# A graph attention layer on eight cores: constants as columns in one load, earlier maxima, whole tiles to the end, another order of the tail

## The chip, the cores and the metric

One Trainium2 chip, eight cores, one launch of the same program on each. The time is in device microseconds (us) of the slowest core. The kernel before was timed in three runs: 157.29, 158.3 and 158.3 us, median 158.3 us. The cores exchange nothing: each loads its own inputs and stores its own rows of the output.

## The reference

The layer takes 8192 nodes with 128 features (`x`), an 8192 x 8192 matrix of zeros and ones (`adj`), a 128 x 128 weight matrix and four vectors of 128 numbers. All is float32, `adj` is int32. Cut to what is computed:

```python
Wh = h @ W_w.T
e = leaky((Wh @ a1)[:, None] + (Wh @ a2)[None, :])      # slope 0.2
alpha = softmax(where(adj == 0, -1e9, e), axis=1)        # rows without neighbours: 0
agg = alpha @ Wh
elu = where(agg > 0, agg, expm1(agg))
return layer_norm(h + elu) * gamma + beta                # eps 1e-5, over 128 features
```

## The kernel before, in words

Each core owns 1024 rows of the output, as eight **blocks** of 128. It walks over all 8192 nodes as sources, in 64 **tiles** of 128. A tile of `adj`, transposed on the host, is 128 partitions (sources) by 1024 columns (the own rows): 4 KB in each partition, 512 KB. The nodes are rotated on the host so that the own rows are tiles 0 to 7.

*The weights.* With the row's score si and the source's score sj, the exponential of the leaky sum is split in factors. `p` depends on the row alone and lies spread over all partitions in PSUM (`p_one` or `p_two`, 1024 columns). `g` and `q` depend on the source and are one number in each partition. For each tile VectorE (DVE) makes `wgt = min(max(p, g), adj)` in one instruction of 128 x 1024 (`weights`, line 573), and ScalarE (ACT) multiplies the tile of `x` by `q` (`scale_tile`, line 434). `x` has a 129th column that holds `q`, so that one product gives the weighted sum and its denominator.

*The products.* TensorE (PE) takes each tile in eight float32 matmuls, one for each block, with 128 columns of `wgt` as the stationary operand and 129 columns of `x` as the moving one (`product`, line 286). Each shows in the profile as two records of MATMUL. The sums stay in PSUM, in four banks, one for each **part**: blocks 0 to 2, 3 and 4, 5 and 6, and 7.

*Three stages.* The factors need a maximum over the scores sj, and the scores are only there when `x` has been loaded. So the tiles are worked in stages, 0 to 15, 16 to 39 and 40 to 63, each with the maximum over what is known by then, and ACT rescales the sums in PSUM between them (`rescale`, line 420). A maximum takes three steps on two engines: DVE reduces along the free dimension (`part_max`, line 533), PE spreads the result over the partitions with a matmul against the identity (`column_max`, line 290), and DVE reduces again (`whole_max`, line 542). `MAX_AT` says at which tile this happens.

*The loads.* All are issued by SyncE (SP) on one queue, in the order of `loads_of` (line 45): `x` in 16 groups of four tiles, 258 KB each, `adj` in tiles. There are 20 buffers of `adj`; from tile 20 on SP waits until DVE is done with the tile 20 earlier. After tile 40 come the constants (`load_tail`, line 238): the transposed weight matrix, `gamma` and `beta`. The latter two are rows of 512 bytes, read with `partition_broadcast(P)`: each of the 128 partitions gets the same row.

*The end before.* The last twelve tiles are loaded, weighted and multiplied in two **spans** of columns, blocks 0 to 4 first and then blocks 5 to 7 (`load_end`, `end_tile`). Of these twelve, the last six are multiplied block by block (`end_block`), so that a block is complete before the next is begun.

*The tail.* For each part ACT copies the sums out of PSUM (`take_sums`), PE transposes them (`turn`), ACT copies again (`take_turned`), PE multiplies by the weight matrix (`project`), ACT takes the exponential and the positive half (`exponential`, `positive`), and DVE does the rest: the reciprocal of the denominator (`invert`), the sum with `x`, mean and variance, centring with `gamma`, scaling with `beta`. GpSimd (POOL) takes the power -0.5, SP stores. Each engine does its steps in the order in which they are written. Around the span proper, PE also runs matmuls on zeros (`warm`, line 272), whose result nobody reads, in the waits of the beginning.

Of the kernel before, what the change touches and what calls it, by code (L numbers as in the profile page):

```python
# [14 lines left out]
P = 128  # L15
N = 8192
D = 128
ROWS = N // CORES
NT = N // P
# [11 lines left out]
ENDS = 12  # L31
BY_BLOCK = 6
SPANS = [(0, 5), (5, OWN)]
# [7 lines left out]
X_AT = {0: 4, 2: 5, 4: 6, 6: 7, 8: 8, 10: 9, 14: 10, 18: 11, 22: 12, 26: 13, 30: 14, 34: 15}  # L41
# [3 lines left out]
def loads_of():  # L45

    order = [f"x{n}" for n in range(FIRST_GROUPS)] + ["a0"]
    for t in range(1, NT - ENDS):
        if t - 1 in X_AT:
            order.append(f"x{X_AT[t - 1]}")  # L50
        order.append(f"a{t}")
        if t == 40:
            order.append("tail")
    for c in range(len(SPANS)):
        order += [f"{'bc'[c]}{t}" for t in range(NT - ENDS, NT)]
    return order
# [15 lines left out]
def gat_kernel(nc, x_flat, adj_t, a_and_w, w_t, gamma, beta, out):  # L72

    ctx = ExitStack()
    with ctx:
# [19 lines left out]
        wt_sb = sb("wt_sb", [P, D])  # L95
        gamma_sb = sb("gamma_sb", [P, D])
        beta_sb = sb("beta_sb", [P, D])
# [26 lines left out]
        v_ps = p_two[:, 0:2 * D]  # L124

# [5 lines left out]
        turn_ps = [(p_two, p_two, p_one, p_two)[k][:, 0:512] for k in range(len(PARTS))]  # L131
        proj_ps = [(p_two, p_two, p_one, p_two)[k][:, 512:1024] for k in range(len(PARTS))]
# [3 lines left out]
        tail_loaded = sem("tail_loaded")  # L136
        adj_loaded = [sem(f"adj_loaded{k}") for k in range(BUFS)]
        late_loaded = [sem(f'late_loaded{k}') for k in range(ENDS)]
# [25 lines left out]
        end_ready = sem("end_ready")  # L164
# [38 lines left out]
        def span(c):  # L203

            return slice(SPANS[c][0] * P, SPANS[c][1] * P)

        def end_sem(t, c):

            return adj_loaded[t % BUFS] if c == 0 else late_loaded[t - (NT - ENDS)]

# [6 lines left out]
        @block.sync  # L217
        def _(sp):
            def load_x(n):
                first, count = GROUPS[n]  # L220
                rows = x_flat[first * P * DB:(first + count) * P * DB].rearrange("(p c) -> p c", p=P)
                sp.dma_start(x_sb[:, first:first + count, :].rearrange("p b k -> p (b k)"), rows).then_inc(
                    x_loaded[n], 16)

            def load_adj(t):
                if t >= BUFS:

                    sp.wait_ge(e_ready, t - BUFS + 1)
                sp.dma_start(adj_sb[:, t % BUFS, :], adj_t[t, :, :]).then_inc(adj_loaded[t % BUFS], 16)

            def load_end(t, c):

                if c == 0:

                    sp.wait_ge(e_ready, t - BUFS + 1)
                sp.dma_start(adj_sb[:, t % BUFS, span(c)], adj_t[t, :, span(c)]).then_inc(end_sem(t, c), 16)
# [12 lines left out]

            sp.dma_start(aw_sb[:, :], a_and_w).then_inc(w_loaded, 16)  # L250
            for load in loads_of():
                if load == "tail":
                    load_tail()
                elif load[0] == "x":
                    load_x(int(load[1:]))
                elif load[0] in "bc":
                    load_end(int(load[1:]), "bc".index(load[0]))
                else:
                    load_adj(int(load[1:]))
            for k in range(len(PARTS)):  # L260
                store(k)

            sp.wait_ge(out_stored, 16 * len(PARTS))

        @block.tensor
        def _(pe):
# [28 lines left out]

            def tile(t):
# [15 lines left out]
            def end_block(b):  # L312
                for t in range(NT - BY_BLOCK, NT):
                    mm = product(t, b)
                mm.then_inc(block_done, 1)

            def end_tile(t, c):

                pe.wait_ge(end_ready, c * ENDS + t - (NT - ENDS) + 1)
                for b in range(*SPANS[c]):  # L320
                    product(t, b)

            def turn(k):
# [3 lines left out]
                if k in (1, 3):  # L327

                    pe.wait_ge(num_t_ready, (k + 1) // 2)
# [4 lines left out]
            def project(k):  # L334
# [3 lines left out]
                pe.wait_ge(tail_loaded, 16 * 3)  # L338
                if k in (1, 3):

                    pe.wait_ge(pos_ready, PARTS[k // 2][1])
# [25 lines left out]
            pe.wait_ge(scaled, NT)  # L367
            for t in range(NT - ENDS, NT - BY_BLOCK):
                end_tile(t, 0)
            pe.wait_ge(end_ready, ENDS)  # L370
            for b in range(4):
                end_block(b)
            turn(0)
            end_block(4)
            project(0)
            for t in range(NT - ENDS, NT - BY_BLOCK):
                end_tile(t, 1)
                if t == NT - ENDS + 1:
                    turn(1)
                if t == NT - ENDS + 3:  # L380
                    project(1)
            pe.wait_ge(end_ready, 2 * ENDS)
            end_block(5)
            end_block(6)
            end_block(7)
            turn(2)
            turn(3)
# [4 lines left out]
        def _(act):  # L392
# [87 lines left out]
            for t in range(1, STAGES[0][1]):  # L480
                scale_tile(t)
            for s in (1, 2):
# [28 lines left out]
        def _(dve):  # L511
# [79 lines left out]
            def end_tile(t, c):  # L591

                dve.wait_ge(used, t - SLOTS + 1)
                dve.wait_ge(end_sem(t, c), 16 * (t // BUFS + 1) if c == 0 else 16)
                weights(t, span(c)).then_inc(end_ready, 1)

# [78 lines left out]
            for t in range(1, NT - ENDS):  # L675
# [18 lines left out]
            for c in range(len(SPANS)):  # L694
                for t in range(NT - ENDS, NT):
                    end_tile(t, c)

            dve.wait_ge(tail_loaded, 16 * 3)
            invert(0)
            for k in range(len(PARTS)):  # L700
# [32 lines left out]
def build_program(nc):  # L733
# [7 lines left out]
    w_t = given("w_t", [D, D])  # L741
    gamma, beta = (given(name, [D]) for name in ("gamma", "beta"))
    out = nc.dram_tensor("out", [ROWS, D], F32, kind="ExternalOutput").ap()
    gat_kernel(nc, x_flat, adj_t, a_and_w, w_t, gamma, beta, out)
# [32 lines left out]
```

## Time and profile before

One execution was profiled. Its time was 158.32 us, and its slowest core, core 7, spanned 156.5 us from the first to the last instruction, so 1.8 us lie around the span.

| core 7, of 156.5 us | busy us | share |
|---|---|---|
| PE, matmuls | 134.2 | 86% |
| DVE | 114.2 | 73% |
| ACT | 38.6 | 25% |
| queue of SP's DMAs, over 16 engines | | 78.3% |

A page has the span in 40 slices of 3.9 us, each with the busy tenths of every engine, with the clock that TensorE was granted (`PEclk`, in tenths of full speed) and with the GB/s that the core's DMA engines moved. The chain of waits goes back from the last instruction: from each piece of work to what released it. The stretches give busy time, granted clock, DMA share and GB/s between two times. The timeline merges like instructions of an engine; in brackets it has the idle time before them and what ended it. A DMA issue is shown with the time from its issue to its landing.

### The profile page before, as it was taken

The numbers are of one execution on the slowest core, as the hardware profiler recorded it, in microseconds if no ns is written. First come the engines' busy times: TensorE is split into PE (matmuls) and PEld (weight loads), VectorE is DVE, ScalarE is ACT, GpSimd is POOL, SyncE is SP. The second block draws the span as 40 slices with busy tenths as digits, with TensorE's granted clock in tenths as the row PEclk, the third lists the DMA queues.
The fourth block names the chain that finished last, engine by engine and source line by source line (L and its number), as shares of the span: only waits on it lengthen the run. The fifth ranks groups of instructions, "written<-read, shape, count | busy, mean of one in ns | idle before, by whom it ended". The sixth has DMA issues, their size and how long they took to land.

```text
span 156.5 us, 2929 instructions; the slowest of 8 cores (149.3 to 156.5 us)
## 1 busy us (share of the span) xinstructions
PE 134.2 (86%) x1103; PEld 127.9 (82%) x1103; DVE 114.2 (73%) x296; ACT 38.6 (25%) x126; POOL 4.0 (3%) x12
## 2 busy tenths in 40 slices
PE   5829899999989999999999996999999179999500
PEld 2615799999979999999999986999999179999400
DVE  0585899994999887968875918796687598061893
ACT  3015920000259900000000689100000000341520
POOL 2000000000000000000000000000000000011111
PEclk9995999999999999999999999999999956999955
DMA  6799999999999999999995499999999970000111
GB/s 99 214 303 327 311 327 315 326 341 330 351 312 302 316 320 352 342 314 320 327 338 162 109 308 324 372 309 197 286 316 310 270 282 33 0 0 4 50 34 50
DMA packets 14926, 38.76 MB, mean 248 GB/s; under 512 B 1600, under 2 KB 4672, under 8 KB 14912
## 3 DMA queue, kind: packets, MB, share of 16 engines
q1 hardware_dynamic: 14912, 38.58, 78.3%
q8 instruction: 9, 0.15, 0.3%
q14 instruction: 5, 0.04, 0.1%
HBM read 38.04 MB, written 0.52 MB: 246 GB/s over the span
## 4 chain that ended last, share of the span: by engine, by line
PE 52%; DMA 21%; DVE 16%; issue 5%; ACT 2%; POOL 1%; SPq 1%; POOLq 0%; DVEq 0%; ACTq 0%
PE acc L287 47%; DMA adj_sb<-adj_t 21%; DVE wgt L575 6%; DVE junk L529 3%; PE acc L275 2%; DVE agg L558 1%; DVE junk L517 1%; DVE work L654 1%; ACT work L459 1%; PE p_one L282 1%; PE p_two L343 1%; ACT p_one L396 1%; DVE stats L627 1%; DVE top L545 1%; PE p_two L351 1%
## 5 line engine op out<-in xcount | busy, mean ns | idle before, releaser
L287 PE MATMUL acc<-x_sb,wgt 128*128 128x129 f32 x896 | 105.9, 280 | 6.9 <-DVE wgt L575 6.7
L287 PEld LDWEIGHTS acc<-x_sb,wgt 128*128 128x128 f32 x896 | 103.9, 196 | 8.2 <-DVE wgt L575 7.8
L575 DVE SCALAR_TENSOR_TENSOR wgt<-p_one,g_cols,adj_sb 128x1024 f32<-128x1024 f32 (+3 forms) x53 | 52.4, 1020 | 11.9 <-DMA adj_sb<-adj_t 11.0
L575 DVE SCALAR_TENSOR_TENSOR wgt<-p_two,g_cols,adj_sb 128x1024 f32<-128x1024 f32 x24 | 30.3, 1281 | 5.1 <-DMA adj_sb<-adj_t 5.0
L437 ACT ACTIVATE x_sb<-x_sb,q_cols 128x128 f32<-128x128 f32 x56 | 16.9, 414 | 0.1
L287 PE MATMUL acc<-own_scaled,wgt 128*128 128x129 f32 x128 | 14.7, 276 | 0.6 <-DVE wgt L575 0.6
L287 PEld LDWEIGHTS acc<-own_scaled,wgt 128*128 128x128 f32 x128 | 14.5, 192 | 0.8 <-DVE wgt L575 0.8
L529 DVE CUSTOM_DVE_ANT_0 junk<-x_sb,work 128x128 f32<-128x128 f32 x64 | 14.6, 289 | 0.3 <-DVE wgt L575 0.3
L403 ACT ACTIVATE g_cols<-gap 128x24 f32<-128x24 f32 (+1 forms) x3 | 0.6, 215 | 49.3 <-DVE gap L550 49.3
L444 ACT COPY sums<-acc 128x258 f32<-128x258 f32 (+2 forms) x4 | 1.5, 375 | 41.0 <-PE acc L287 41.0
L275 PE MATMUL acc<-zeros 128*128 128x387 bf16 x25 | 7.9, 474 | 1.9 <-POOL zeros L727 1.9
L610 DVE SCALAR_TENSOR_TENSOR work<-work,x_sb 128x256 f32<-128x256 f32 (+2 forms) x4 | 1.7, 426 | 7.7 <-ACT work L459 7.7
L275 PEld LDWEIGHTS acc<-zeros 128*128 128x128 bf16 x25 | 3.4, 138 | 4.6 <-issue 2.6
L719 POOL TENSOR_TENSOR rstd<-var_eps,minus_half 128x2 f32<-128x2 f32 (+2 forms) x4 | 2.9, 716 | 149.4 <-DVE var_eps L638 149.4
L517 DVE CUSTOM_DVE_ANT_0 junk<-x_sb,work 128x128 f32<-128x128 f32 x8 | 1.8, 287 | 5.7 <-ACT work L469 5.7
L529 DVE DVE_READ_ACCUMULATOR2_ANT s_cols<- 128x1 f32 x64 | 5.5, 85 | 0.0
L282 PEld LDWEIGHTS p_one<-ident,si_cols 128*128 128x128 f32 x16 | 1.9, 189 | 4.3 <-DVE si_cols L517 4.3
L282 PE MATMUL p_one<-ident,si_cols 128*128 128x128 f32 x16 | 2.3, 288 | 3.5 <-DVE si_cols L517 3.5
L431 ACT ACTIVATE acc<-acc,shrink 128x129 f32<-128x129 f32 x16 | 4.3, 358 | 1.3 <-PE acc L287 1.3
L545 DVE TENSOR_REDUCE top<-p_two 128x1 f32<-128x128 f32 x2 | 0.6, 291 | 4.2 <-PE p_two L293 4.2
L396 ACT ACTIVATE p_one<-agg 128x512 f32<-128x512 f32 x4 | 2.4, 597 | 3.3 <-DVE agg L558 3.3
L558 DVE TENSOR_SCALAR agg<-si_sb,top 128x512 f32<-128x512 f32 x6 | 2.9, 482 | 0.0
(54 smaller groups left out, 44.7 us busy)
## 6 DMA issues: line engine op xcount, KB each, us to landing
adj_sb<-adj_t SPq DMA_DIRECT2D x52, 512.0 KB, 17.7
x_sb<-x_flat SPq DMA_DIRECT2D x16, 258.0 KB, 15.1
adj_sb<-adj_t SPq DMA_DIRECT2D x12, 320.0 KB, 17.4
adj_sb<-adj_t SPq DMA_DIRECT2D x12, 192.0 KB, 11.7
out<-work SPq DMA_DIRECT2D x2, 128.0 KB, 1.8
out<-work SPq DMA_DIRECT2D x1, 192.0 KB, 2.1
aw_sb<-a_and_w SPq DMA_DIRECT2D x1, 65.0 KB, 2.2
wt_sb<-w_t SPq DMA_DIRECT2D x1, 64.0 KB, 14.4
```

Source lines behind the costliest of these rows:

```text
L275: nc.tensor.matmul(acc[:, n % BANKS, 0:3 * DB], zeros[:, 0:P], zeros[:, :], start=True, stop=True, skip_group_check=True)
L282: mm = nc.tensor.matmul(p_one[:, b * P:(b + 1) * P], si_cols[:, b:b + 1].broadcast_to([P, P]), ident[:, :], start=True, stop=True)
L287: return nc.tensor.matmul(acc_of(b), wgt[:, t % SLOTS, b * P:(b + 1) * P], table_of(t), start=False, stop=t == NT - 1, skip_group_check=True)
L396: nc.scalar.activation((p_one, p_two)[s % 2][:, halves(h)], rise[:, halves(h)], ACT.Exp, scale=SLOPE - 1.0).then_inc(p_ready, 1)
L431: nc.scalar.activation(acc_of(b), acc_of(b), ACT.Copy, scale=shrink[:, s, b:b + 1]).then_inc(rescaled, 1)
L437: nc.scalar.activation(table_of(t)[:, 0:D], x_sb[:, t, 0:D], ACT.Copy, scale=q_cols[:, t:t + 1]).then_inc(scaled, 1)
L517: ins = nc.vector.tensor_tensor_reduce(junk[:, 2 + h, k, :], x_sb[:, b, 0:D], v1_row, 1.0, 0.0, ALU.mult, ALU.add, si_cols[:, b:b + 1])
L529: ins = nc.vector.tensor_tensor_reduce(junk[:, n % 2, k, :], x_sb[:, t, 0:D], v2_row, 1.0, 0.0, ALU.mult, ALU.add, s_cols[:, t:t + 1])
L545: nc.vector.reduce_max(top_of(s), max_ps_of(s), AX_X).then_inc(top_ready, 1)
L558: nc.vector.tensor_scalar(rise[:, halves(h)], si_sb[:, halves(h)], top_of(s), 0.0, ALU.add, ALU.max).then_inc(rise_ready, 1)
L575: return nc.vector.scalar_tensor_tensor(out=wgt[:, t % SLOTS, part], in0=(p_one, p_two)[s % 2][:, part], scalar=g_cols[:, t:t + 1], in1=ad ...
L719: nc.gpsimd.tensor_tensor(rstd[:, b0:b1], var_eps[:, b0:b1], minus_half[:, b0:b1], ALU.pow).then_inc(rstd_ready, 1)
```

## The change

- `w_t`, `gamma` and `beta` become one input of 128 x 130 (`w_t_and_rows`): the transposed matrix, with `gamma` and `beta` as its last two columns. It is one load, `wgb_sb`, behind tile 4 of `adj` and no longer behind tile 40. The two columns are spread along the partitions by PE ahead of tile 8 (`widen_rows`, two matmuls against the identity, into `p_two`) and copied to `wide_sb` by ACT behind the scaling of tile 15.
- All 64 tiles are loaded and weighted whole. `ENDS` is 6: PE takes tiles 0 to 57 as they come, waits once for the weights of tile 63, and then multiplies the last six by block.
- At the beginning PE does the first maximum ahead of the second spread; the matmuls on zeros are 6, 2 and 5 there, and were 2, 2 and 10. The later maxima stand one tile earlier on PE (`t - 1 in MAX_AT`). The groups 4 to 8 of `x` are loaded and scored one tile later.
- In the tail PE's transposes and projections stand at other places between the blocks, the parts alternate between `p_one` and `p_two`, and DVE inverts the denominators of the next part ahead of the statistics of this one.

```diff
-ENDS = 12
-BY_BLOCK = 6
-SPANS = [(0, 5), (5, OWN)]
+ENDS = 6
...
-X_AT = {0: 4, 2: 5, 4: 6, 6: 7, 8: 8, 10: 9, 14: 10, 18: 11, 22: 12, 26: 13, 30: 14, 34: 15}
+X_AT = {1: 4, 3: 5, 5: 6, 7: 7, 9: 8, 10: 9, 14: 10, 18: 11, 22: 12, 26: 13, 30: 14, 34: 15}
...
-        turn_ps = [(p_two, p_two, p_one, p_two)[k][:, 0:512] for k in range(len(PARTS))]
-        proj_ps = [(p_two, p_two, p_one, p_two)[k][:, 512:1024] for k in range(len(PARTS))]
+        turn_ps = [(p_one, p_two)[k % 2][:, 0:512] for k in range(len(PARTS))]
+        proj_ps = [(p_one, p_two)[k % 2][:, 512:1024] for k in range(len(PARTS))]
...
             def load_tail():
-                sp.dma_start(wt_sb[:, :], w_t).then_inc(tail_loaded, 16)
-                sp.dma_start(gamma_sb[:, :], gamma.partition_broadcast(P)).then_inc(tail_loaded, 16)
-                sp.dma_start(beta_sb[:, :], beta.partition_broadcast(P)).then_inc(tail_loaded, 16)
+                sp.dma_start(wgb_sb[:, :], w_t_and_rows).then_inc(tail_loaded, 16)
...
+            def widen_rows():
+
+                pe.wait_ge(tail_loaded, 16)
+                for n in range(2):
+                    mm = nc.tensor.matmul(wide_ps[:, n * D:(n + 1) * D],
+                                          wgb_sb[:, D + n:D + n + 1].broadcast_to([P, P]), ident[:, :],
+                                          start=True, stop=True)
+                mm.then_inc(rows_wide, 1)
...
             spread(0)
+            warm(6)
+            column_max(0)
             warm(2)
             spread(1)
-            warm(2)
-            column_max(0)
-            warm(10)
+            warm(5)
             clear()
             for t in range(NT - ENDS):
-                if t - 2 in MAX_AT:
-                    column_max(MAX_AT[t - 2])
+                if t - 1 in MAX_AT:
+                    column_max(MAX_AT[t - 1])
+                if t == 8:
+                    widen_rows()
                 tile(t)

+            pe.wait_ge(e_ready, NT)
             pe.wait_ge(scaled, NT)
...
             for k in range(len(PARTS)):
                 add_exponential(k)
                 if k > 0:
                     scale(k - 1)
                 add_positive(k)
+                if k + 1 < len(PARTS):
+                    invert(k + 1)
                 statistics(k)
                 moments(k)
                 variance(k)
-                if k + 1 < len(PARTS):
-                    invert(k + 1)
                 centre(k)
```

On the queue of SP, around the constants (`wt_sb`, `gamma_sb`, `beta_sb` before, `wgb_sb` now; `x3` is three in a row). Before:

```order
L222 DMA x_sb<-x_flat 128x516
L229 DMA adj_sb<-adj_t 128x1024 x6
L239 DMA wt_sb<-w_t 128x128
L240 DMA gamma_sb<-gamma 128x128
L241 DMA beta_sb<-beta 128x128
L229 DMA adj_sb<-adj_t 128x1024 x11
L236 DMA adj_sb<-adj_t 128x640 x12
L236 DMA adj_sb<-adj_t 128x384 x12
```

Now, first at the constants and then at the end of the loads:

```order
L219 DMA adj_sb<-adj_t 128x1024
L222 DMA wgb_sb<-w_t_and_rows 128x130
L219 DMA adj_sb<-adj_t 128x1024
L212 DMA x_sb<-x_flat 128x516
```

```order
L219 DMA adj_sb<-adj_t 128x1024 x4
L212 DMA x_sb<-x_flat 128x516
L219 DMA adj_sb<-adj_t 128x1024 x29
```

The three loads between the tiles of `adj` are one load near the start, and the stream behind the last group of `x` is whole tiles only.

On PE, from the last tiles to the end (`acc` are the sums, `sums` their copies that are transposed, `num_t` the transposed copies that are projected). Before:

```order
L287 MATMUL acc<-x_sb,wgt 128x129 x182
L331 MATMUL p_two<-ident,sums 128x128 x3
L287 MATMUL acc<-x_sb,wgt 128x129 x6
L343 MATMUL p_two<-wt_sb,num_t 128x128 x3
L287 MATMUL acc<-x_sb,wgt 128x129 x6
L331 MATMUL p_two<-ident,sums 128x128 x2
L287 MATMUL acc<-x_sb,wgt 128x129 x6
L343 MATMUL p_two<-wt_sb,num_t 128x128 x2
L287 MATMUL acc<-x_sb,wgt 128x129 x24
L331 MATMUL p_one<-ident,sums 128x128 x2
L331 MATMUL p_two<-ident,sums 128x128
```

Now:

```order
L266 MATMUL acc<-x_sb,wgt 128x129 x206
L311 MATMUL p_one<-ident,sums 128x128 x3
L266 MATMUL acc<-x_sb,wgt 128x129 x3
L323 MATMUL p_one<-wgb_sb,num_t 128x128 x3
L266 MATMUL acc<-x_sb,wgt 128x129 x9
L311 MATMUL p_two<-ident,sums 128x128 x2
L266 MATMUL acc<-x_sb,wgt 128x129 x3
L323 MATMUL p_two<-wgb_sb,num_t 128x128 x2
L266 MATMUL acc<-x_sb,wgt 128x129 x9
L311 MATMUL p_one<-ident,sums 128x128 x2
L266 MATMUL acc<-x_sb,wgt 128x129 x2
L311 MATMUL p_two<-ident,sums 128x128
```

Behind the first projection 48 products of the end were left before, and 23 are left now; the third transpose stands ahead of the last two products.

On DVE, the second part of the tail (`den` and `rden` are the denominators and their reciprocals of the next part). Before:

```order
L619 SCALAR_TENSOR_TENSOR agg<-agg,work 128x256
L627 BN_STATS stats<-agg 128x6 x2
L633 BN_AGGR mean_var<-stats 128x2 x2
L638 TENSOR_SCALAR var_eps<-mean_var 128x2
L601 TENSOR_SCALAR den<-sums 128x2
L604 RECIPROCAL rden<-den 128x2
L644 SCALAR_TENSOR_TENSOR work<-agg,mean_var,gamma_sb 128x128 x2
```

Now:

```order
L597 SCALAR_TENSOR_TENSOR agg<-agg,work 128x256
L579 TENSOR_SCALAR den<-sums 128x2
L582 RECIPROCAL rden<-den 128x2
L605 BN_STATS stats<-agg 128x6 x2
L611 BN_AGGR mean_var<-stats 128x2 x2
L616 TENSOR_SCALAR var_eps<-mean_var 128x2
L622 SCALAR_TENSOR_TENSOR work<-agg,mean_var,wide_sb 128x128 x2
```

The two small instructions on the denominators stand ahead of the statistics.

## Rows read from the trace of the kernel before

**Rows 1.** Spans of two cores, with the mean granted clock.

```profile
core 0: 149.4 us, clock 0.955
core 7: 156.5 us, clock 0.943
```

**Rows 2.** The page's 40 slices of core 7: GB/s moved.

```profile
GB/s 99 214 303 327 311 327 315 326 341 330 351 312 302 316 320 352 342 314 320 327 338 162 109 308 324 372 309 197 286 316 310 270 282 33 0 0 4 50 34 50
```

**Rows 3.** Chain of waits of core 7: start, us, what.

```profile
89.92 17.02 DMA adj_sb<-adj_t
...
109.14 16.06 DMA adj_sb<-adj_t
...
134.58 0.33 PE p_two L331 x3
...
136.25 0.67 PE p_two L343 x6
...
144.30 0.02 issue
```

**Rows 4.** Issues at 70.5, 71.6, 72.4 on core 7: KB, us to landing.

```profile
wt_sb<-w_t SPq DMA_DIRECT2D x1, 64.0 KB, 14.4
gamma_sb<-gamma SPq DMA_DIRECT2D x1, 64.0 KB, 16.4
beta_sb<-beta SPq DMA_DIRECT2D x1, 64.0 KB, 19.5
```

**Rows 5.** The same of one tile each: tile 40, issued at 66.3, tile 41 at 74.3.

```profile
adj_sb<-adj_t SPq DMA_DIRECT2D x1, 512.0 KB, 19.7
...
adj_sb<-adj_t SPq DMA_DIRECT2D x1, 512.0 KB, 19.5
```

**Rows 6.** Stretches of core 7; PEclk, DMA share and GB/s are the last three numbers.

```profile
45.73:83.58 37.85, 37.85 (x336) 37.70 (x337) 30.53 (x62) 8.39 (x31) 0.00 (x0) 1.00 0.99 323
84.00:88.00 4.00, 3.94 (x35) 3.75 (x34) 3.92 (x8) 1.16 (x4) 0.00 (x0) 1.00 0.27 63
94.00:104.00 10.00, 8.71 (x78) 8.71 (x79) 8.30 (x7) 4.55 (x16) 0.00 (x0) 1.00 1.00 349
104.00:110.00 6.00, 6.00 (x56) 6.00 (x55) 4.41 (x4) 0.00 (x0) 0.00 (x0) 1.00 0.93 213
112.00:128.00 16.00, 11.69 (x97) 11.49 (x97) 12.20 (x16) 0.00 (x0) 0.00 (x0) 0.91 0.97 303
126.23:131.90 5.67, 5.67 (x26) 5.67 (x27) 5.67 (x12) 0.00 (x0) 0.00 (x0) 0.50 0.40 149
```

**Rows 7.** The same stretch of core 0.

```profile
84.00:88.00 4.00, 3.94 (x35) 3.75 (x34) 2.75 (x5) 0.94 (x3) 0.00 (x0) 1.00 0.76 222
```

**Rows 8.** Timeline of core 7 around the third stage, PE and DVE.

```profile
83.81 9.79 PE L287 MATMUL acc<-x_sb,wgt 128*128 128x129 f32 x80
...
93.96 1.28 DVE L575 SCALAR_TENSOR_TENSOR wgt<-p_one,g_cols,adj_sb 128x1024 f32<-128x1024 f32 x1 [3.28 <-DMA adj_sb<-adj_t]
```

**Rows 9.** Who waited for whom on core 7: total, times, longest.

```profile
DVE top L545 <- PE p_two L293: 4.2, 2, 2.2
```

**Rows 10.** Timeline of PE before the last products: core 5, core 3; then core 3's stretch.

```profile
122.09 5.63 PE L287 MATMUL acc<-x_sb,wgt 128*128 128x129 f32 x48 [1.00 <-DVE wgt L575]
...
121.58 6.60 PE L287 MATMUL acc<-x_sb,wgt 128*128 128x129 f32 x42 [1.85 <-DVE wgt L575]
...
122.00:126.00 4.00, 4.00 (x24) 4.00 (x22) 4.00 (x9) 0.00 (x0) 0.00 (x0) 0.57 0.70 246
```

**Rows 11.** Timeline of the tail on core 7, ACT.

```profile
136.28 0.38 ACT L444 COPY sums<-acc 128x258 f32<-128x258 f32 x1 [0.86 <-PE acc L287]
...
136.96 0.88 ACT L459 ACTIVATE work<-p_two,rden 128x128 f32<-128x128 f32 x3 [0.29 <-PE p_two L343]
137.72 0.89 ACT L465 ACTIVATE agg<-p_two,rden 128x128 f32<-128x128 f32 x3
...
148.11 0.63 ACT L459 ACTIVATE work<-p_one,rden 128x128 f32<-128x128 f32 x2 [1.50 <-DVE rden L604]
```

More of the change, by code:

```diff
@@ L47, in loads_of @@
     order = [f"x{n}" for n in range(FIRST_GROUPS)] + ["a0"]
-    for t in range(1, NT - ENDS):
+    for t in range(1, NT):
         if t - 1 in X_AT:
@@ L51, in loads_of @@
         order.append(f"a{t}")
-        if t == 40:
+        if t == 4:
             order.append("tail")
-    for c in range(len(SPANS)):
-        order += [f"{'bc'[c]}{t}" for t in range(NT - ENDS, NT)]
     return order
@@ L69, in part_of, with gat_kernel @@
     return next(k for k, (b0, b1) in enumerate(PARTS) if b < b1)
-def gat_kernel(nc, x_flat, adj_t, a_and_w, w_t, gamma, beta, out):
+def gat_kernel(nc, x_flat, adj_t, a_and_w, w_t_and_rows, out):
     ctx = ExitStack()
@@ L124, in gat_kernel @@
         v_ps = p_two[:, 0:2 * D]
+        wide_ps = p_two[:, 0:2 * D]
+        wt_sb = wgb_sb[:, 0:D]
+        gamma_sb, beta_sb = (wide_sb[:, n, :] for n in range(2))
         def max_ps_of(s):
             return (p_two, p_two, p_one)[s][:, 512:512 + P]
[L131 to L132 removed]
+        turn_ps = [(p_one, p_two)[k % 2][:, 0:512] for k in range(len(PARTS))]
+        proj_ps = [(p_one, p_two)[k % 2][:, 512:1024] for k in range(len(PARTS))]
         w_loaded = sem("w_loaded")
@@ L136, in gat_kernel @@
         tail_loaded = sem("tail_loaded")
+        rows_wide = sem("rows_wide")
+        rows_ready = sem("rows_ready")
         adj_loaded = [sem(f"adj_loaded{k}") for k in range(BUFS)]
-        late_loaded = [sem(f'late_loaded{k}') for k in range(ENDS)]
         consts_ready = sem("consts_ready")
@@ L201, in table_of @@
             return own_scaled[:, t, :] if t < OWN else x_sb[:, t, :]
[L203 to L209, printed above, removed]
         def halves(h):
@@ L310, in tile, with end_block @@
                 mm.then_inc(used, 1)
[L312 to L321, printed above, removed]
+            def end_block(b, n0=0, n1=ENDS):
+                for n in range(n0, n1):
+                    mm = product(NT - ENDS + n, b)
+                if n1 == ENDS:
+                    mm.then_inc(block_done, 1)
             def turn(k):
@@ L481, in _ @@
                 scale_tile(t)
+            act.wait_ge(rows_wide, 1)
+            nc.scalar.copy(wide_sb[:, :, :].rearrange("p n k -> p (n k)"), wide_ps).then_inc(rows_ready, 1)
+            act.wait_ge(rows_ready, 1)
             for s in (1, 2):
@@ L589, in tile @@
                 weights(t, slice(0, ROWS)).then_inc(e_ready, 1)
[L591 to L595, printed above, removed]
             def invert(k):
@@ L674, in _ @@
             dve.sem_inc(e_ready, 1)
-            for t in range(1, NT - ENDS):
+            for t in range(1, NT):
                 if t - 1 in X_AT:
@@ L693, in _ @@
                 tile(t)
[L694 to L698, printed above, removed]
+            dve.wait_ge(rows_ready, 1)
             invert(0)
@@ L740, in build_program @@
     a_and_w = given("a_and_w", [D, 2 + D])
-    w_t = given("w_t", [D, D])
-    gamma, beta = (given(name, [D]) for name in ("gamma", "beta"))
+    w_t_and_rows = given("w_t_and_rows", [D, D + 2])
     out = nc.dram_tensor("out", [ROWS, D], F32, kind="ExternalOutput").ap()
-    gat_kernel(nc, x_flat, adj_t, a_and_w, w_t, gamma, beta, out)
+    gat_kernel(nc, x_flat, adj_t, a_and_w, w_t_and_rows, out)
 def kernel(x, adj, L0_gnn_W_w, L0_gnn_a1, L0_gnn_a2, L0_gnn_gamma, L0_gnn_beta):
@@ L757 @@
         "a_and_w": np.concatenate([np.stack([np.asarray(L0_gnn_a1), np.asarray(L0_gnn_a2)], axis=1), w], axis=1),
-        "w_t": np.ascontiguousarray(w.T),
-        "gamma": np.ascontiguousarray(L0_gnn_gamma),
-        "beta": np.ascontiguousarray(L0_gnn_beta),
+        "w_t_and_rows": np.concatenate(
+            [w.T, np.stack([np.asarray(L0_gnn_gamma), np.asarray(L0_gnn_beta)], axis=1)], axis=1),
     }
```

48 lines of the change are left out of this document (18 added, 30 removed).

## The prediction

> **What bounds the kernel now.** I read the spans of the cores first. Core 7 takes 156.5 us and core 0 only 149.4, with the same program [rows 1]; so something costs some cores 7 us that it does not cost the others. The slices of core 7 show where. Its DMA engines move 300 to 350 GB/s nearly to the end, but there is a hole of two slices at 82 to 90 us (162 and 109 GB/s) and a shallower one at 106 to 109 (197) [rows 2]. The chain of waits names the consequence: behind 89.9 us it runs through 17.0 and then 16.1 us of landings of `adj`, up to 125.2 us, and through PE only behind that [rows 3]. So in the second half the stream of `adj` is the bound, and PE waits for it.
>
> The first hole lies where the constants are loaded. The transposed matrix lands at 70.5 + 14.4 = 84.9 us, `gamma` at 88.0, `beta` at 91.9 [rows 4]. Tile 40, issued ahead of them, lands at 66.3 + 19.7 = 86.0, and tile 41, issued behind them, at 93.8 [rows 5]. From 84 to 88 us the engines of core 7 move 63 GB/s and are busy for 0.27 of the time [rows 6]: they are not overloaded, they wait. On core 0 the same stretch has 222 GB/s [rows 7]. DVE then waits 3.28 us for tile 41 [rows 8].
>
> **What goes: the two broadcasts.** A whole tile is 524,288 bytes. At 349 GB/s, the rate at 94 to 104 us, where only whole tiles pass [rows 6], it takes 1.50 us. The distance from tile 40 to tile 41 is 7.8 us, so the hole costs core 7 6.3 us. In their place comes one load of 128 x 520 bytes, each row read once; at the 323 GB/s of the stretch with `x` [rows 6] that is 0.2 us.
>
> **What goes: the split columns.** From 112 to 128 us, where the split loads land, the rate is 303 GB/s, and at the beginning of the split (104 to 110 us) it is 213 [rows 6]. Now all tiles are whole. Their pace is bounded by 349 GB/s (1.50 us) and 303 (1.73 us); the longest stretch of undisturbed whole tiles, with `x` among them, has 323 (1.62 us). I take 335, between the two rows of whole tiles: 1.565 us. Behind tile 40 come 23 tiles, 36.0 us. **Last landing:** 86.0 + 0.2 + 36.0 = 122.2 us. DVE needs 1.28 us for the last weights [rows 8], so PE can begin the last six tiles at **123.5 us**.
>
> The Trainium skill (HBM Reference, Specifications) gives two cores that stream together about 358 GB/s each. By that figure a tile would take 1.46 us, the last would land at 119.9 us, and PE's own pace, below, would be the end: 147.6 us in all. The 349 GB/s of the row stand close under it.
>
> **PE's own pace.** From 45.73 to 83.58 us PE is never idle and does 336 records, 21 tiles, in 37.85 us [rows 6]: 1.80 us a tile, 0.225 us a product. Tile 36 begins at 83.81 [rows 8], and 22 tiles later, at 123.4 us, PE would stand before the last six. The earlier maxima and the shorter beginning move that forward: DVE waits up to 2.2 us for PE's maximum [rows 9], which now stands a tile, 1.8 us, earlier. The gain is between 0 and 2.2 us; I take 1.4, since the loads limit it, and so PE arrives at 122.0 us. It then **waits 1.5 us** for the weights of tile 63, the new wait of the change; behind it stand all 48 last products and with them the tail.
>
> **The rest of the sum.** Ahead of the first projection's end PE has 25 products (5.6 us), three transposes (0.33) and three projections (0.67) [rows 3]: 6.6 us. From there to the end of block 6 it took 144.30 - 136.92 = 7.4 us before [rows 3]. Now there are 17 products (3.8 us), two transposes (0.22) and two projections (0.45), and a wait: block 4 ends 1.1 us behind the first projection, then ACT does 0.38, 0.88 and 0.89 us [rows 11] and a copy like the first ahead of PE's second projection, 3.4 us with their overlaps, where PE arrives after 2.9. That is 0.5 us of waiting and 5.0 us in all. From the end of block 6 to the end of the span it took 156.5 - 144.3 = 12.2 us. Here the denominators come earlier: ACT idled 1.50 us for them [rows 11], a gain of 0 to 1.5 us; but DVE now gets the second part before it is done with the first, and it has work all the way. I leave 12.2 us, with the bounds 11 and 13. Together 6.6 + 5.0 + 12.2 = **23.8 us**, and the span is 123.5 + 23.8 = 147.3 us.
>
> **The clock.** On core 5 PE idled 1.00 us ahead of its last products and ran on at full clock; on core 3 it idled 1.85 us, and the mean granted clock of 122 to 126 us is 0.57 [rows 10], close to the lower level of 1.2 GHz. On core 7 26 records took 5.67 us at 0.50 [rows 6], 2.8 us lost; on core 3 about 1.7 of 4 us. My 1.5 us lie between the two, and the slowest of eight cores counts. I put half of 1.7 us into the sum: 148.2 us of span.
>
> Edits that I cost at nothing: the two matmuls of `widen_rows` (0.45 us, as the two projections) stand ahead of tile 8, where the stream of loads sets the pace for the next forty tiles; without that cover they would cost 0.45 us. ACT's copy lies in its long wait for the second stage. The later scoring of `x` only trades places with a tile on DVE. SP waits for nothing new; the constants pass its queue early.
>
> Around the span lie 158.32 - 156.5 = 1.8 us, and the profiled run is the median of the three. **Forecast: 148.2 + 1.8 = 150.0 us.** Its own bounds are 147.6 us (349 GB/s: 122.0 + 23.8 + 1.8, no fall of the clock) and 152 (323 GB/s: 124.8 us, 1.7 us for the clock).
>
> **Rivals.**
>
> *The second hole stays.* If the dip at 104 to 110 us belongs not to the split but to that place of the stream, it takes (349 - 213) x 6 / 349 = 2.3 us: the last landing is 124.5 us, PE waits 3.8 us, the clock falls for 2.8 us, and the time is 125.8 + 23.8 + 2.8 + 1.8 = 154.2 us. For it speaks that all cores have it, against it that it stands where the first columns of a split load must come. Chance 0.20, with everything from 152 to 156.7.
>
> *The broadcasts are not the cause.* Both loads move 64 KB in rows of 512 bytes, on 128 partitions. The Trainium skill (DMA: Bandwidth & Descriptors, Specifications and Rules for kernel authors) has 512 bytes as enough for line rate and 128 outer rows as enough for all 16 engines; by that the two loads together would be worth some 0.4 us. The hole would then be something else, and stay: tile 41 at 93.8, the last at 93.8 + 22 x 1.565 = 128.2, and 129.5 + 23.8 + 2.8 + 1.8 = 157.9 us. Against it speak 63 GB/s at a DMA share of 0.27 just while these loads are under way. Chance 0.06, within 1%.
>
> *Slower: the whole last tile comes late.* Before, PE multiplied blocks 0 to 4 while the last columns were still under way. Now it may begin the last six tiles only when all of tile 63 is there. If the hole stays and the whole tiles keep only the 303 GB/s of the end, the last lands at 93.8 + 22 x 1.73 = 131.9 us, and the time is 133.2 + 23.8 + 2.8 + 1.8 = 161.6 us. It decides from 156.5 - 23.8 - 2.8 = 129.9 us on as the start of the last six, a last landing at 128.6. Against it speak the same rows as for the forecast. Chance 0.05.
>
> **Numbers.** Forecast 0.66, second hole 0.20, no cause 0.06, slower 0.05, and 0.03 for a time under 147.6 us. A measurement of this kernel tells 1% from no change: faster means under 156.7 us, slower over 159.9. Faster 0.66 + 0.20 + 0.03 = 0.89, the same 0.06, slower 0.05. The range goes from 147.6 to 154.5 us: the forecast's own bounds and the second hole.
>
> **What will show it.** Right: no slice under 280 GB/s between 10 and 118 us; cores within 3 us of each other; the constants' landing near 20 us; the last landing at 121 to 124 us; one wait of PE of 0.5 to 3 us ahead of the block products; a wait of about half a microsecond ahead of the second projection; DVE without idle behind the second part. Wrong: a hole at 82 to 90 us in spite of all, a last landing behind 126 us, or DVE's tail longer than 12.2 us behind block 6.

## The result and the profile after

The changed kernel takes **152.7 us** (median of four runs, 152.1 to 153.0) against 158.05 us for the kernel before beside it: a ratio of 0.967, with the interval 0.962 to 0.971. The forecast was 150.0 us with a range of 147.6 to 154.5. In a second series, further below, the same kernel took 153.2 us against 157.1. One execution of the last kernel below took 164.6 us, with all four cores of one die at a mean clock of 0.86 to 0.87; it is left out there.

The profiled execution took 152.65 us, with 150.9 us of span on core 7. The spans (and mean granted clocks), which answer to [rows 1]:

```profile
core 3: 148.2 us, clock 0.982
...
core 5: 148.5 us, clock 0.983
...
core 7: 150.9 us, clock 0.964
```

The seven microseconds between the cores are now 2.7. The 40 slices of core 7, which answer to [rows 2], with the granted clock in tenths above them:

```profile
PEclk9999999999999999999999999999999997799955
...
GB/s 114 188 311 315 320 324 331 321 336 338 340 301 312 304 322 338 354 299 327 339 348 324 316 306 332 293 356 365 291 306 358 326 40 0 0 0 7 52 35 52
```

Both holes are gone: no slice between 11 and 120 us is under 291 GB/s. The clock has a dent of two slices (7, 7), though, at 124 to 132 us. Three stretches of core 7, which answer to [rows 6] (PEclk, DMA share and GB/s are the last three numbers):

```profile
84.00:88.00 4.00, 4.00 (x39) 4.00 (x38) 3.87 (x7) 2.31 (x8) 0.00 (x0) 1.00 1.00 320
94.00:104.00 10.00, 10.00 (x92) 10.00 (x91) 7.79 (x7) 2.79 (x10) 0.00 (x0) 1.00 0.99 334
104.00:110.00 6.00, 6.00 (x56) 6.00 (x56) 4.84 (x4) 0.00 (x0) 0.00 (x0) 1.00 1.00 307
```

320 GB/s stand where 63 stood, and 307 where 213 stood. The constants cost nothing that the slices show: they are issued at 8.0 us and land 11.7 us later. The third stage shows when its tiles landed. Tile 40 is issued at 69.0 us and lands 17.8 us later, at 86.8; tile 63 is issued at 103.7 and lands at 123.6:

```profile
adj_sb<-adj_t SPq DMA_DIRECT2D x1, 512.0 KB, 19.9
```

The weights of these tiles, in the view by tiles, have their first and last start right behind the two landings:

```profile
L559 DVE SCALAR_TENSOR_TENSOR wgt<-p_one,g_cols,adj_sb x24: 1283/1284/1285, 86.9 to 123.7; 128x1024 f32<-128x1024 f32 x24
```

From tile 40 to tile 63 it is 36.8 us for 23 tiles, 1.60 us each or 328 GB/s. The timeline of core 7 then has the end:

```profile
117.79 4.41 PE L266 MATMUL acc<-x_sb,wgt 128*128 128x129 f32 x38
...
125.08 6.82 PE L266 MATMUL acc<-x_sb,wgt 128*128 128x129 f32 x44 [2.88 <-DVE wgt L559]
...
137.12 0.71 PE L323 MATMUL p_two<-wgb_sb,num_t 128*128 128x128 f32 x4 [0.50 <-ACT num_t L432]
...
138.99 0.37 ACT L425 COPY sums<-acc 128x258 f32<-128x258 f32 x1 [1.92 <-PE acc L266]
...
140.87 0.33 PE L311 MATMUL p_two<-ident,sums 128*128 128x128 f32 x1 [0.35 <-ACT sums L425]
...
144.72 0.37 ACT L440 ACTIVATE work<-p_two,rden 128x128 f32<-128x128 f32 x1 [1.68 <-DVE rden L582]
```

PE is done with tile 57 at 122.2 us and stands still for 2.88 us until DVE has weighted tile 63. It waits twice more, 0.50 and 0.35 us, for ACT's copies. Behind the long wait it is slow. Three rows, the first of core 7, the other two of core 5, where the wait was even longer:

```profile
126.50:129.90 3.40, 3.40 (x18) 3.40 (x17) 0.00 (x0) 0.00 (x0) 0.00 (x0) 0.50 0.00 0
```

```profile
124.39 5.18 PE L266 MATMUL acc<-x_sb,wgt 128*128 128x129 f32 x44 [3.11 <-DVE wgt L559]
```

```profile
125.00:129.00 4.00, 4.00 (x38) 4.00 (x38) 0.00 (x0) 0.00 (x0) 0.00 (x0) 1.00 0.00 0
```

Core 7 runs 3.4 us at 1.2 GHz and so loses 1.7; core 5 idled 3.11 us and lost nothing. Core 1 fell too, and its span and that of core 7 are the only ones above 150 us; the six cores that kept 2.4 GHz here need 148.2 to 149.0.

### The profile page after: what moved, and what is told of

The parts are those of the page before. It is cut to its first block, busy times and chain, and to the rows that moved or that the text cites. A ratio compares the mean times of both kernels' runs of the same rounds, so it can differ in the third digit from the quotient of the medians.

```text
span 150.9 us, 2903 instructions; the slowest of 8 cores (148.2 to 150.9 us)
## 1 busy us (share of the span) xinstructions
PE 133.1 (88%) x1106; PEld 126.8 (84%) x1106; DVE 113.2 (75%) x284; ACT 38.8 (26%) x127; POOL 4.1 (3%) x12
## 4 chain that ended last, share of the span: by engine, by line
DMA 56%; PE 23%; DVE 11%; ACT 3%; issue 3%; SPq 1%; POOL 0%; POOLq 0%; DVEq 0%
DMA adj_sb<-adj_t 52%; PE acc L266 20%; DVE wgt L559 7%; DMA x_sb<-x_flat 4%; ACT work L440 1%; DVE work L632 1%; SPq L212 1%; PE p_one L261 1%; ACT p_one L377 1%; DVE junk L513 1%; PE p_one L323 1%; ACT agg L446 1%; DVE stats L605 1%; POOL rstd L694 0%; PE p_two L323 0%
## 5 line engine op out<-in xcount | busy, mean ns | idle before, releaser
L266 PE MATMUL acc<-x_sb,wgt 128*128 128x129 f32 x896 | 104.3, 278 | 3.5 <-DVE wgt L559 3.4
L266 PEld LDWEIGHTS acc<-x_sb,wgt 128*128 128x128 f32 x896 | 102.8, 194 | 4.3 <-DVE wgt L559 4.0
L559 DVE SCALAR_TENSOR_TENSOR wgt<-p_one,g_cols,adj_sb 128x1024 f32<-128x1024 f32 (+1 forms) x41 | 51.0, 1257 | 9.9 <-DMA adj_sb<-adj_t 8.8
L266 PE MATMUL acc<-own_scaled,wgt 128*128 128x129 f32 x128 | 15.3, 278 | 1.0 <-DVE wgt L559 1.0
L254 PE MATMUL acc<-zeros 128*128 128x387 bf16 x24 | 6.6, 420 | 1.9 <-POOL zeros L702 1.9
L254 PEld LDWEIGHTS acc<-zeros 128*128 128x128 bf16 x24 | 2.8, 119 | 3.7 <-POOL zeros L702 1.9
L579 DVE TENSOR_SCALAR den<-sums 128x2 f32<-128x2 f32 (+2 forms) x4 | 0.6, 160 | 6.6 <-ACT sums L425 6.6
## 6 DMA issues: line engine op xcount, KB each, us to landing
wgb_sb<-w_t_and_rows SPq DMA_DIRECT2D x1, 65.0 KB, 11.7
```

The costliest lines, as they stand in the source:

```text
L254: nc.tensor.matmul(acc[:, n % BANKS, 0:3 * DB], zeros[:, 0:P], zeros[:, :], start=True, stop=True, skip_group_check=True)
L266: return nc.tensor.matmul(acc_of(b), wgt[:, t % SLOTS, b * P:(b + 1) * P], table_of(t), start=False, stop=t == NT - 1, skip_group_check=True)
L559: return nc.vector.scalar_tensor_tensor(out=wgt[:, t % SLOTS, part], in0=(p_one, p_two)[s % 2][:, part], scalar=g_cols[:, t:t + 1], in1=ad ...
```

## The experiments

The theory of the first series was that the two broadcast loads make the hole, and that the whole tiles give a further gain by their higher rate. After that series it was that the whole gain comes from taking the broadcasts away, and that the new end (whole tiles, six tiles multiplied by block) costs a wait of PE and sometimes a fall of the clock. The rivals were that small packets or the place behind tile 40 make the hole, and that the whole tiles carry the gain. The constants alone, the rows apart, the broadcasts back and the three tiles by block ran in the first series, beside a median of 157.2 us for the kernel before; the other four ran in the second, beside 157.1 us.

### The constants alone

The kernel before, with nothing changed but the constants, as in the change:

```diff
-        if t == 40:
+        if t == 4:
             order.append("tail")
...
+                if t == 8:
+                    widen_rows()
                 tile(t)
...
-                sp.dma_start(wt_sb[:, :], w_t).then_inc(tail_loaded, 16)
-                sp.dma_start(gamma_sb[:, :], gamma.partition_broadcast(P)).then_inc(tail_loaded, 16)
-                sp.dma_start(beta_sb[:, :], beta.partition_broadcast(P)).then_inc(tail_loaded, 16)
+                sp.dma_start(wgb_sb[:, :], w_t_and_rows).then_inc(tail_loaded, 16)
```

> The kernel before with the constants alone changed: one load of 128 x 130 behind tile 4, the two columns spread by PE ahead of tile 8; split columns, maxima and tail as before. Theory (the two broadcast loads were the hole, and the whole tiles give a further gain by the higher rate): the hole at 82 to 90 us goes, the dip to some 213 GB/s at the first split loads stays, all cores come close to core 0 of before (149.4 us) or under it; 149 to 152 us, so at least four fifths of the 5.6 us. If the time is below the 152.7 us of the whole change, the whole tiles cost something. Rival (the whole tiles carry the gain, the constants little): 155 to 158 us, with a hole left at 82 to 90 us.

Measured: **150.9 us**, ratio 0.963 (0.958 to 0.967). That is at least all that the whole change gives (152.7 us). Core 7, two stretches, and PE's timeline up to the end of its big products:

```profile
84.00:88.00 4.00, 3.94 (x35) 3.75 (x34) 2.30 (x5) 0.50 (x3) 0.00 (x0) 1.00 1.00 296
...
104.00:110.00 6.00, 6.00 (x56) 6.00 (x55) 5.37 (x7) 0.00 (x0) 0.00 (x0) 1.00 0.99 320
```

```profile
99.78 27.19 PE L289 MATMUL acc<-x_sb,wgt 128*128 128x129 f32 x242
126.80 0.49 PE L342 MATMUL p_two<-ident,sums 128*128 128x128 f32 x3
```

PE has no idle time ahead of its last products or behind them, on this core or on any other: the loads no longer bound the end of this kernel, PE does. And the second dip at 104 to 110 us is gone (320 GB/s for 213), though the split columns are all still there; that it would stay was expected, and wrong.

### The same loads from rows apart

The kernel before, with `gamma` and `beta` written out 128 times in HBM, so that each partition reads a row of its own. Place, queue, bytes and packets stay.

```diff
-                sp.dma_start(gamma_sb[:, :], gamma.partition_broadcast(P)).then_inc(tail_loaded, 16)
-                sp.dma_start(beta_sb[:, :], beta.partition_broadcast(P)).then_inc(tail_loaded, 16)
+                sp.dma_start(gamma_sb[:, :], gamma).then_inc(tail_loaded, 16)
+                sp.dma_start(beta_sb[:, :], beta).then_inc(tail_loaded, 16)
```

> The kernel before with gamma and beta laid out 128 times each in HBM by the host, so that the same two loads of 64 KB, with the same 128 packets of 512 bytes at the same place in the stream, read 128 different rows and no longer one row 128 times. Theory A (many reads of one row of HBM are the cause): the hole goes, 84 to 88 us at over 280 GB/s, beta lands within 16 us of its issue, 149 to 152 us. Rival B (small packets, or the place behind tile 40, are the cause): the hole stays at under 100 GB/s on the slow cores, 157 to 159 us.

Measured: **150.5 us**, ratio 0.960 (0.956 to 0.963). The stretches of core 7:

```profile
84.00:88.00 4.00, 3.94 (x36) 3.75 (x35) 3.45 (x6) 0.94 (x3) 0.00 (x0) 1.00 0.95 299
...
104.00:110.00 6.00, 6.00 (x56) 6.00 (x55) 5.34 (x7) 0.00 (x0) 0.00 (x0) 1.00 0.99 326
```

Neither hole nor dip. So it is not the 128 packets of 512 bytes, nor their place in the queue, but that all 128 read the same 512 bytes. The result is that of the constants alone: the early load and the two matmuls of `widen_rows` give nothing beyond avoiding these reads.

The separate rows are not free, though. Tile 40, issued at 65.1 us on core 7, and tile 41, issued behind the three loads at 72.5:

```profile
adj_sb<-adj_t SPq DMA_DIRECT2D x1, 512.0 KB, 19.3
```

```profile
adj_sb<-adj_t SPq DMA_DIRECT2D x1, 512.0 KB, 16.6
```

They land 4.7 us apart (84.4 and 89.1), where it was 7.8 with the broadcasts; on the other cores it is 2.5 to 3.4 us. With PE as the bound this does not show in the time.

### The change with the broadcasts back

The change, but with the three loads of before behind tile 40, and without `widen_rows` and ACT's copy.

```diff
-        if t == 4:
+        if t == 40:
             order.append("tail")
...
-                sp.dma_start(wgb_sb[:, :], w_t_and_rows).then_inc(tail_loaded, 16)
+                sp.dma_start(wt_sb[:, :], w_t).then_inc(tail_loaded, 16)
+                sp.dma_start(gamma_sb[:, :], gamma.partition_broadcast(P)).then_inc(tail_loaded, 16)
+                sp.dma_start(beta_sb[:, :], beta.partition_broadcast(P)).then_inc(tail_loaded, 16)
```

> The changed kernel with the three loads of the constants as before, behind tile 40, the two rows broadcast, and without the two matmuls and the copy that spread the columns; everything else of the change stays. Theory (the hole is theirs, and whole tiles to the end leave nothing to hide it): tile 41 lands about 6 us late on the slow cores, the last landing is at 129 to 130 us, PE idles 8 us and its clock falls; 158 to 161 us, as slow as the kernel before or slower. Rival (the constants are not the cause): 152 to 154 us.

Measured: 157.3 us, ratio **1.000** (0.997 to 1.004), under the expected 158 to 161. All the other edits together are worth nothing without this one. The slices of its slowest core, 6, and then 84 to 88 us on core 6 and on core 7:

```profile
GB/s 105 206 317 325 327 307 332 334 327 335 346 300 319 324 329 343 298 314 325 363 330 178 110 310 325 369 314 248 313 340 345 341 117 0 0 0 6 51 34 51
```

```profile
84.00:88.00 4.00, 4.00 (x38) 4.00 (x37) 3.93 (x7) 2.42 (x8) 0.00 (x0) 1.00 0.39 53
```

```profile
84.00:88.00 4.00, 4.00 (x38) 4.00 (x38) 3.30 (x7) 2.59 (x9) 0.00 (x0) 1.00 0.83 236
```

The hole is back (178 and 110), and so is the dip five slices later (248), with whole tiles only. This time core 6 has the hole and core 7 is spared, the other way round from [rows 6, 7]. The timeline of core 6 shows what it costs:

```profile
93.02 1.28 DVE L543 SCALAR_TENSOR_TENSOR wgt<-p_one,g_cols,adj_sb 128x1024 f32<-128x1024 f32 x1 [4.84 <-DMA adj_sb<-adj_t]
```

```profile
129.19 7.67 PE L264 MATMUL acc<-x_sb,wgt 128*128 128x129 f32 x44 [4.19 <-DVE wgt L543]
```

DVE waits 4.84 us for tile 41, and PE 4.19 us for tile 63, where 8 were expected. From 104 to 110 us, the stretch of the dip in [rows 6], core 6 has 259 GB/s.

### The change again

The change itself, in the second series, as a control.

> The changed kernel itself, unchanged, beside the others of this series on the same chip, so that they are compared with it and not only with the kernel before. Both theories: 151 to 153 us.

Measured: 153.2 us (152.0 to 154.1), ratio 0.974 (0.968 to 0.980): three of the six executions under 152.5, three over 153.9. Two cores, 4 and 0, with all but the same wait:

```profile
124.40 6.82 PE L266 MATMUL acc<-x_sb,wgt 128*128 128x129 f32 x44 [2.43 <-DVE wgt L559]
```

```profile
123.53 5.18 PE L266 MATMUL acc<-x_sb,wgt 128*128 128x129 f32 x44 [2.38 <-DVE wgt L559]
```

Core 4 takes 6.82 us for the same products that core 0 does in 5.18. In this execution five cores fell (spans 149.7 to 150.2) and three did not (147.4 to 148.1).

### Zeros in the wait

The change with twelve matmuls on the `zeros` tile ahead of the wait for tile 63; they write `p_two`, which nobody reads in between.

```diff
+FILL = 12
...
+            for n in range(FILL):
+                nc.tensor.matmul(p_two[:, 0:3 * DB], zeros[:, 0:P], zeros[:, :], start=True, stop=True,
+                                 skip_group_check=True)
             pe.wait_ge(e_ready, NT)
```

> The changed kernel with twelve matmuls on zeros (387 columns, into p_two, read by nobody) ahead of PE's wait for the weights of tile 63, some 2 us of work in a wait of 2 to 3 us. Theory (the slowest core is the one whose clock fell in that wait, 3.4 us at half speed, 1.7 us): no core shows a granted clock under full between 20 and 138 us, the spans lie within 1 us of each other, and the time falls by 1 to 1.8 us against the change. Rival (the clock is not what makes the slowest core slow, or the zeros end late and delay the blocks): within 0.5 us of the change, or slower.

Measured: **150.8 us**, ratio 0.959 (0.956 to 0.963), 2.4 us less than the change beside it and more than expected. On core 0, which kept its clock in the control too, PE starts the last products when it did there. Core 4 shows the gain: at 125 to 129 us it has a clock of 0.57 in the control (second row) and the full one here (third row):

```profile
123.62 5.18 PE L267 MATMUL acc<-x_sb,wgt 128*128 128x129 f32 x44 [0.29 <-DVE wgt L563]
```

```profile
125.00:129.00 4.00, 4.00 (x24) 4.00 (x23) 0.00 (x0) 0.00 (x0) 0.00 (x0) 0.57 0.00 0
```

```profile
125.00:129.00 4.00, 4.00 (x38) 4.00 (x38) 0.00 (x0) 0.28 (x1) 0.00 (x0) 1.00 0.00 0
```

No core falls between 20 and 138 us, and the spans are 147.5 to 148.8. The gain is over the 1.7 us of one fall. The kernel's time is that of its slowest core, and in the two executions of the control at 154.1 us cores with a mean clock of 0.942 to 0.963 needed 151.8 to 152.3; where their clock was lost is not shown, as these two have no trace.

### Three tiles by block

The change with three tiles instead of six multiplied by block.

```diff
-ENDS = 6
+ENDS = 3
+SPLIT = 2
...
-            end_block(3, 0, 4)
+            end_block(3, 0, SPLIT)
             turn(0)
-            end_block(3, 4, ENDS)
+            end_block(3, SPLIT, ENDS)
```

(and so for blocks 5 and 7).

> The changed kernel with the last three tiles by block and no longer the last six; the transposes stand two products into a block. Theory (the last landing sets when the blocks may begin, and what stands behind it on PE counts in full): the blocks begin at 125 us as now, PE has 24 products fewer behind that and 10 or 11 fewer ahead of the first projection, 2.4 us; it idles under 1 us ahead of the blocks and keeps its clock, another 1.7 us on the slowest core; 148 to 150 us. Rival (the tail on ACT and DVE is the bound from the first part on, and blocks of three products are too short to cover ACT's copies): PE waits ahead of every transpose, and the time stays within 1 us of 152.7.

Measured: **150.6 us**, ratio 0.960 (0.956 to 0.963), a little over the expected 148 to 150. PE comes to tile 63 when its weights are there, and no clock falls at the end. The gain (2.6 us against the median of the control) is less than the wait and the fall together (2.88 and 1.7). The timeline of PE on core 7 shows a part of the reason:

```profile
134.44 0.71 PE L324 MATMUL p_two<-wgb_sb,num_t 128*128 128x128 f32 x4 [0.94 <-ACT num_t L433]
...
137.27 0.33 PE L312 MATMUL p_two<-ident,sums 128*128 128x128 f32 x1 [0.54 <-ACT sums L426]
```

With fewer products left to stand beside ACT's copies, the two small waits grow from 0.50 and 0.35 to 0.94 and 0.54 us. And from PE's last projection (138.5 us, 142.1 in the change) to the end of the span core 7 now takes 9.4 us and not 8.8. The rest is not accounted for.

### All but the end

The constants alone, with the new beginning, the maxima a tile earlier and the denominators earlier as well: the whole change without whole tiles and the new order of PE's end.

```diff
-X_AT = {0: 4, 2: 5, 4: 6, 6: 7, 8: 8, 10: 9,
+X_AT = {1: 4, 3: 5, 5: 6, 7: 7, 9: 8, 10: 9,
...
+            warm(6)
+            column_max(0)
             warm(2)
             spread(1)
-            warm(2)
-            column_max(0)
-            warm(10)
+            warm(5)
...
-                if t - 2 in MAX_AT:
-                    column_max(MAX_AT[t - 2])
+                if t - 1 in MAX_AT:
+                    column_max(MAX_AT[t - 1])
...
+                if k + 1 < len(PARTS):
+                    invert(k + 1)
                 statistics(k)
```

> The whole change but its end: constants as columns, new beginning, earlier maxima and earlier denominators, but the last twelve tiles in split columns and PE's tail order as before. Theory (with the constants mended the end is bound by PE, not by the loads; the whole tiles only bring back a wait of 2 to 3 us on PE and a fall of its clock, which eats the 2 us that the new beginning brings): PE has no idle ahead of its last products, and with the beginning 2 us earlier than in the kernel with the constants alone (150.9 us) the time is 148 to 149.5 us, 2% under the change. Rival (the split loads with their lower rate cost as much as they save): 151 to 153 us, as the change.

Measured: **148.6 us** (148.3 to 150.4), ratio 0.948 (0.943 to 0.954), the best of all, 4.6 us under the change beside it. In two of its six executions, at 150.1 and 150.4 us, the slowest core has a mean clock of 0.965 and 0.972 and a span over 148 us. The slowest core of its profile, and PE's one wait there:

```profile
core 3: 146.7 us, clock 0.985
```

```profile
119.45 5.63 PE L289 MATMUL acc<-x_sb,wgt 128*128 128x129 f32 x48 [0.79 <-DVE wgt L591]
```

Between this core and core 7 of the change are 4.2 us of span: 2.1 us of this wait, 0.85 for the two small waits and 1.7 for the clock, 4.6 together, less some tenths elsewhere. So the end of the change costs what the other three edits give, and more. The wait and the clock, 3.8 of the 4.6, stand at tile 63 and so go with the whole tiles, the small waits with the new order of the tail; that is argued, as a kernel with the one and without the other was not run.

The whole tiles do bring the higher rate that the prediction counted on. The last load of the kernel with the split kept, issued at 115.7 us on core 3, lands at 125.7, 2 us behind tile 63 of the change:

```profile
adj_sb<-adj_t SPq DMA_DIRECT2D x1, 192.0 KB, 10.0
```

But it holds three blocks of one tile, and PE has the other blocks to work on until then.

### The change with the old beginning

The change, with the beginning, the places of the scoring of `x` and of the maxima as before:

```diff
-X_AT = {1: 4, 3: 5, 5: 6, 7: 7, 9: 8, 10: 9,
+X_AT = {0: 4, 2: 5, 4: 6, 6: 7, 8: 8, 10: 9,
...
-            warm(6)
-            column_max(0)
             warm(2)
             spread(1)
-            warm(5)
+            warm(2)
+            column_max(0)
+            warm(10)
...
-                if t - 1 in MAX_AT:
-                    column_max(MAX_AT[t - 1])
+                if t - 2 in MAX_AT:
+                    column_max(MAX_AT[t - 2])
```

> The changed kernel with the beginning, the places of the maxima and the loads of x as before; constants, whole tiles and the new tail stay. Theory (with whole tiles the last landing sets when the blocks begin, so what PE gains at the beginning is only waited out ahead of them): PE comes 1.5 to 2 us later to that wait and idles under 1 us there, the clock does not fall, and the time is the same as the change or up to 1.5 us less. Rival (the beginning counts in full): 1.5 to 2 us slower than the change.

Measured: 151.5 us (151.3 to 152.0), ratio 0.964 (0.960 to 0.968). Taking away an edit that saves time makes the change a little *faster*, by 1.6 us as the two ratios have it. Core 7 of this kernel, 8 to 20 us and the first long run of PE on tiles, and then that run on core 4 of the control:

```profile
47.39 38.01 PE L266 MATMUL acc<-x_sb,wgt 128*128 128x129 f32 x336 [0.74 <-DVE wgt L559]
```

```profile
8.00:20.00 12.00, 8.67 (x43) 6.32 (x42) 7.65 (x44) 5.82 (x19) 0.00 (x0) 0.72 1.01 325
```

```profile
43.70 36.74 PE L266 MATMUL acc<-x_sb,wgt 128*128 128x129 f32 x320 [0.43 <-DVE wgt L559]
```

The new beginning brings PE to its long run 3.7 us earlier, part of it because the clock does not fall there at the start (0.72 with the old beginning). But the stream of loads ends no earlier (tile 63 lands at 122.7 us on core 7 here, at 123.0 on core 4 of the control), so a part of this is only waited out ahead of tile 63. With the old beginning that wait is gone on seven cores and 0.58 us on one, no clock falls there, and all eight spans are 149.5 to 149.7 us. The three cores of the control that kept their clock are still quicker, 147.4 to 148.1, so the new beginning pays there, 1.4 to 2.3 us of the 3.7; the five that fell, 149.7 to 150.2, have lost that again, and the slowest core is the time. With the zeros in the wait both are kept (150.8 us). In the kernel with the split kept, the same beginning and maxima, with the denominators, count: 150.9 against 148.6 us.

## Why the prediction was right, and where it was not

**The broadcasts as the cause: shown.** Undone in the change, they bring the time back to 157.3 us; taken away alone they give 150.9. The rival "the broadcasts are not the cause" stood on the size and number of their packets. The Trainium skill (DMA: Bandwidth & Descriptors, Specifications) has 512 bytes as enough for line rate. For 128 separate rows the rate of the trace agrees: 299 GB/s in their stretch. For 128 reads of one row the measurement decides: 53 to 63.

**The range: in part luck.** The 152.7 us lie above the forecast's own upper bound, 152. They are inside the range only because it was drawn out to 154.5 for the second hole, and that hole did not stay.

**The split columns: this step failed, with no harm to the sum.** The prediction put the 213 GB/s at 104 to 110 us down to the beginning of the split. With the split and without the broadcasts the stretch has 320 and 326 GB/s; with the broadcasts and without the split, 259. So the dip is a second cost of the broadcasts, some 18 us behind the first. The rival "the second hole stays" was priced on the same misreading: it gave the dip to its place in the stream, which no edit changes. What makes the dip is open: the engines are busy in it (a share of 0.93 in [rows 6]), unlike in the hole. Its distance from the hole is about what a tile takes from issue to landing (17.7 us in the median of the kernel before); whether that is the reason was not tried.

**The last landing: 123.6 instead of 122.2 us.** The tiles took 1.60 us, not 1.565 (0.8 us over 23 tiles), and tile 40 came 0.8 us later, of which 0.2 were allowed for. The Trainium skill's 358 GB/s (HBM Reference, Specifications) was reached in single slices (356 to 365), not over the stretch (328).

**PE's arrival: 122.2 us, forecast 122.0.** The 1.4 us for maxima and beginning came out as 1.2. They were a pick between 0 and 2.2, and no run took the two apart. With the late landing the wait was 2.88 us and not 1.5, the one term that was mis-sized most.

**The clock: 1.7 us, not 0.85.** Half a fall was put in because 1.5 us lay between a wait with a fall and one without. The wait came out at about 2 to 3 us on every core, some cores fell, and the slowest of eight is the time.

**From the last six to the end.** The chain of waits of core 7 has the end of the first projection at 133.7 us and the end of block 6 at 139.0:

```profile
132.89 0.83 PE p_one L323 x6
...
137.84 1.13 PE acc L266 x10
```

To the end of the first projection it took 8.6 us, less 1.7 for the clock 6.9 (forecast 6.6). From there to the end of block 6 it was 5.3 (5.0; the 0.50 us in front of the second projection is there, the 0.35 in front of the last transpose was not foreseen, but falls behind block 6). From there to the end 11.9 us (12.2). Before, ACT waited twice for the denominators, the 1.50 us of [rows 11] and then for the last part:

```profile
151.34 0.37 ACT L459 ACTIVATE work<-p_two,rden 128x128 f32<-128x128 f32 x1 [2.09 <-DVE rden L604]
```

Now the first of these waits is gone and the second is 1.68 us. That shortens the end by only 0.3 us, since DVE has work nearly all the way, as expected.

The sum is off by 1.6 us at the start of the last six, 0.85 in the clock, 0.3, 0.3 and -0.3 in the rest: 2.7 us, the distance from 148.2 to 150.9 us of span.

**What the prediction did not ask.** It priced the whole tiles as a gain in rate and a small wait. The rate came (the last landing 2 us earlier), but against the split the whole tiles are a loss, 4.6 us with the order that goes with them: the split lets PE multiply blocks 0 to 4 of the last tiles while the other columns are under way, and so covers just the microseconds in which the last tile lands. The rival "the whole last tile comes late" had the mechanism, but only together with a hole that stays.

## What to carry to other kernels

Do not load one short row onto 128 partitions by a broadcast in the middle of a stream, on several cores at once as here; store it 128 times, or load it as a column and spread it by a matmul, which here came to the same (150.5 and 150.9 us). Make each edit alone: a bundle that gains 3% held one edit worth 4%, others worth 1.5% in the kernel with the split kept, and one that took 3% back. And an edit that brings an engine earlier to a wait for a stream gives only a part of what it saves, and the longer wait can cost the clock and with it all of the gain on the slowest core; first see that there is work left to cover the last landing.

## What the runs showed of the hardware

- The 128 reads of the same 512 bytes, twice on each of eight cores, held up the stream of all their core's loads: 43 to 70 GB/s at 84 to 88 us on cores 1, 2, 4 and 7 of the kernel before, at a DMA share of 0.23 to 0.28; their neighbours 0, 3, 5 and 6 had 191 to 223. In both executions with the hole that were read it is one of each two neighbours (0 and 1, 2 and 3, and so on), and which one can change (7 there, 6 above). What decides it, and whether the reads of one core alone would do it, was not tried.
- A wait of PE's length does not tell alone whether the clock falls. Before the same products at the same end, 2.38 us without and 2.43 us with a fall stand beside each other in one execution, and in another 3.11 us without and 2.88 with.
- Matmuls on zeros, whose result nobody uses, in the wait kept the clock up on all eight cores of the profiled execution (2.13 us of them on core 0).
